# The order of two ScalarE jobs, normalise and magnitudes, in a fused convolution kernel on eight cores

## The edit

In ScalarE's part of a step the call of `normalise` for the strip two steps ahead moves in front of the call of `magnitudes` for the strip of this step. No instruction is added or taken away, and no other engine's program is touched.

```diff
                 squares(t)
                 first_and_fft_rows(n, t, k)
                 second_image(t)
-                magnitudes(t, k)
                 if t < STEPS - 2:
                     normalise(*place(t + 2))
+                magnitudes(t, k)
                 beside(2 * t + 1)
```

## The computation

```python
def _forward(x, ...):
    x_0, x_05, x_1 = (x[:, :C0], x[:, C0:C - C0], x[:, C - C0:])
    Y0 = _gate(_mlp(x_0.mean((2, 3)), ...), C0)
    x_0 = _group_conv(x_0, conv0_w[None] * Y0[..., None, None], conv0_b, 1)      # 3x3
    Fre = _frft2d(x_05, _frft_mat(H, alpha), _frft_mat(W, alpha))
    Mix = _group_conv(cat(Fre.real, Fre.imag), conv05_w * Y, conv05_b, 0)        # 1x1
    IFRFT = jnp.abs(_frft2d(Fre_out, _frft_mat(H, -alpha), _frft_mat(W, -alpha))) / (H * W)
    fre = jnp.fft.rfft2(x_1)                                                     # 1x1 mix, then back
    out = jnp.concatenate([x_0, IFRFT, x_1], axis=1)
    return conv_3x3(out, conv2_w) + conv2_b

x = x + _forward(_gn(x), ...)      # x is 16 x 96 x 128 x 128, float32; _gn is a group norm
```

## Where the time went without the edit

| | before |
|---|---|
| time, median of 3 runs | 463.36 us (461.15 to 509.6) |
| time of the profiled execution / its span | 458.34 us / 456.5 us |
| TensorE busy over the span | 404.7 us (89%) |
| VectorE, ScalarE, GpSimd busy | 358.4, 283.4, 154.5 us |
| TensorE busy in 180 to 280 us, in 280 to 380 us, in 380 to 440 us | 98.86, 94.54, 57.72 us |
| VectorE busy in 280 to 380 us | 82.28 us |
| ScalarE idle before the magnitudes, ended by GpSimd's sum | 5.0 us, 21 times |
| granted TensorE clock, mean of the slowest core | 0.975 of full speed |

### One profiled run, no edit

How to read it: one execution, slowest core, us unless ns; L and a number is a source line. 1 busy time by engine, 2 the same in 40 slices (tenths; PEclk the granted TensorE clock), 3 DMA queues, 4 the chain that set the end, 5 groups by cost and what they waited for, 6 DMA issues and landing times. The chain is left out here.

```text
span 456.5 us, 15478 instructions; the slowest of 8 cores (450.4 to 456.5 us)
## 1 busy us (share of the span) xinstructions
PE 404.7 (89%) x5974; PEld 295.9 (65%) x5974; DVE 358.4 (79%) x1031; ACT 283.4 (62%) x612; POOL 154.5 (34%) x181
## 2 busy tenths in 40 slices
PE   0475996978789999999999999899999899999996
PEld 0375996964467767766666766456776566556675
DVE  3774689837999778778588989688988788878865
ACT  1234675566766566576668778477777777676611
POOL 1101115200233234353326335235355443433650
PEclk9997998897999999999999999999999999999999
DMA  7898789576998756978699989988999989978777
GB/s 190 212 238 248 231 233 317 177 201 165 233 205 213 197 148 155 242 169 194 182 238 219 238 180 210 244 194 217 229 249 216 224 213 243 217 197 219 165 140 198
DMA packets 88382, 95.87 MB, mean 210 GB/s; under 512 B 9384, under 2 KB 72694, under 8 KB 88310
## 3 DMA queue, kind: packets, MB, share of 16 engines
q1 hardware_dynamic: 84486, 83.03, 69.0%
q0 software_dynamic: 3824, 11.87, 15.4%
HBM read 69.04 MB, written 25.82 MB: 208 GB/s over the span
## 5 line engine op out<-in xcount | busy, mean ns | idle before, releaser
L969 PE MATMUL bank<-tb,u 96*32 96x256 f32 x3456 | 201.7, 379 | 2.7 <-issue 2.7
L969 PEld LDWEIGHTS bank<-tb,u 96*32 96x32 f32 x3456 | 127.0, 109 | 62.7 <-issue 5.5
L924 PE MATMUL bank<-arena,cur_w 128*32 128x256 f32 x768 | 95.6, 380 | 9.5 <-ACT arena L1202 4.3
L1419 POOL TENSOR_TENSOR arena<-arena 128x256 f32<-128x256 f32 x64 | 51.2, 800 | 155.0 <-ACT arena L1211 110.6
L924 PEld LDWEIGHTS bank<-arena,cur_w 128*32 128x32 f32 x768 | 49.2, 109 | 39.4 <-ACT arena L1202 9.5
L1211 ACT ACTIVATE arena<-bank 128x512 f32<-128x512 f32 x64 | 38.2, 597 | 57.1 <-PE bank L933 56.7
L933 PE MATMUL bank<-arena,cur_freq 101*32 101x256 f32 x512 | 67.8, 382 | 0.0
L1407 POOL TENSOR_TENSOR xlo<-arena,xhi 128x256 fp32r<-128x256 f32 x32 | 24.4, 762 | 119.9 <-ACT xhi L1130 55.5
L1795 DVE SCALAR_TENSOR_TENSOR arena<-dr 96x256 f32<-96x256 f32 x65 | 34.6, 532 | 36.7 <-ACT dr L1266 35.7
L1257 ACT ACTIVATE dr<-bank,cur_bf 64x256 f32<-64x256 f32 x128 | 60.1, 470 | 1.4 <-PE bank L947 0.4
L1266 ACT ACTIVATE dr<-arena 32x256 f32<-32x256 f32 x128 | 52.9, 413 | 8.8 <-POOL arena L1419 5.0
(11 more groups left out here) (204 smaller groups left out, 719.1 us busy)
## 6 DMA issues: line engine op xcount, KB each, us to landing
out<-arena SPq DMA_DIRECT2D x24, 384.0 KB, 3.7
arena<-in_x POOLq DMA_DIRECT2D x23, 384.0 KB, 6.6
planes<-turn_planes SPq DMA_DIRECT2D x32, 256.0 KB, 3.6
arena<-in_x SPq DMA_DIRECT2D x32, 256.0 KB, 5.1
arena<-planes SPq DMA_DIRECT2D x32, 256.0 KB
arena<-in_x SPq DMA_DIRECT2D x63, 128.0 KB, 4.2
arena<-in_x SPq DMA_DIRECT2D x124, 64.0 KB, 4.5
arena<-planes SPq DMA_DIRECT2D x62, 128.0 KB, 5.3
```

What stands on the lines that cost most here:

```text
L924: last = mm(ps_c0[2 * odd * G:(2 * odd + 1) * G, 0:2 * N], cur_w0[n % 2][:, dw, odd, :], here[:, :, dw:dw + N], start=(dw == 0), stop=(dw ...
L969: last = mm(bank[j * G:(j + 1) * G, w * 2 * N:(w + 1) * 2 * N], u2[:, m, dw, third * G:(third + 1) * G], tb[:, g % 2, m, 2 * quarter:2 * q ...
L1419: pool.tensor_tensor(sq[:, 0, :], sq[:, 0, :], sq[:, 1, :], ALU.add).then_inc(sum_sb, 1)
```

## Timing with the edit

The edit cost 1.8% of the run time.

The changed kernel took 468.82 us (median of 6 runs, 465.97 to 510.35), the kernel before 460.83 us (median of 6 runs, 457.84 to 509.6). The ratio is 1.0175, with a 95% interval of 1.0128 to 1.0223: about 8 us slower. The profiled execution of the changed kernel took 468.4 us, with a span of 466.6 us.

A forecast was written before the change was run, and what follows sets the result against it. In the later two thirds, a ring from roots over windows and flips to TensorE was taken to be as long as TensorE's work; 10 us of delays less 3 us, added to 463.4 us, gave 470 us, range 462 to 475.

The forecast's parts named there:

- The ring and its place: Later two thirds of the loop: even-step roots start windows, then odd-step flips, then TensorE; waits as long as TensorE's work.
- The delay of the roots: Normalise, 0.60 us, in front of even-step roots delays them 0.45 us, reaching the flips once a pair of steps.
- Nothing is gained for TensorE: TensorE's eight waits laid to normalise, 4.3 us, are really for the flips; the strip is read two steps later.
- The rival: TensorE's 4.3 us of waits on normalise are real and the windows lose nothing: 459 us; no separate chance given.
- The sum: About 220 to 430 us: some 23 pairs at 0.45 us, 10 us, less 3 us, gives 7 us; earlier steps nothing.
- The 3 us taken off: Deduction from the 10 us for pairs that wait for something else or have a little slack left.

## Looking back

### Why the prediction was right in its total, and what it had missed

The main cause of the outcome: normalise, in front of the roots in even steps, starts VectorE's stretch of windows, folds and flips about half a microsecond later, and TensorE's next even step waits for these flips. With normalise ahead in even steps alone the kernel took 468.74 us, the whole loss, against 468.82 us for the change and 460.83 us for the kernel before; in odd steps alone it took 461.26 us. With the flips made a step earlier the changed order cost nothing: 457.72 us, beside 460.83 us for the same edit in the old order. The direction and the path were foretold; that the total came out so near was in part luck, as the last point shows.

- **The ring and its place.** The prediction said that from the end of the second image's transform on, a chain from the roots over windows and flips to TensorE is as long as TensorE's work, and that the earlier steps are bound by TensorE. It held: of the 8 us, 7.7 us arose between steps 18 and 63 (203.0 us before, 210.7 after). With the flips out of the chain steps 20 to 28 took 33.7 us in either order, against 35.2 before and 36.9 after. In steps 0 to 18 at most 1.3 us were lost, which the spread of the cores does not tell from none.
- **The delay of the roots, 0.45 us, once in every pair of steps.** The size held where VectorE had waited for the roots: the windows start 2.55 and 2.45 us behind the squares in steps 20 and 22 before and 3.00 us after. That it reaches TensorE once a pair did not hold. In steps 24 and 40 the flips had ended 0.7 and 1.8 us ahead of TensorE's next even step, and those pairs lost nothing of TensorE's time (9.07 us in either order). In most steps with transforms the roots are 0.6 us late, and a step there lasts 6.37 us both before and after: the delay is there and costs nothing.
- **Nothing is gained for TensorE.** The waits that the trace laid to normalise, 4.3 us, were read as waits for the flips. So they were: with normalise earlier, the waits ahead of TensorE's first convolutions grew from 9.5 to 16.6 us, and 15.0 us of them are laid to the flips. In seven of the eight waits normalise had ended 0.06 to 0.09 us behind the flips, and the profile lays a wait to whoever ended last; in the eighth it ended 0.34 us behind them. But TensorE started 0.36 to 0.39 us behind the flips in all eight, and the strip normalised there was one that it reads only a step later. The rival, 459 us by saving these waits, fell.
- **The sum, 23 pairs of steps at 0.45 us less 3 us, 7 us.** The total was right (8 us measured, 470 us predicted, 468.8 measured), but its even spread over the pairs was not. In the four pairs of steps from 20 to 28 the loss was 0, 0.79, -0.21 and 1.15 us, counted from ScalarE's squares (L1211) of one even step to those of the next, 1.7 us in all. The -0.21 is no gain: from start to start of TensorE's steps the pairs lost 0, 0.79, 0 and 0.94 us, and before, ScalarE was 0.21 us late for the squares of step 26. The missing term is VectorE's contention with GpSimd, which moves when VectorE's start moves. In the pair of 0.79 us (all sums here are counted from the squares) a delay of 0.55, a new collision of 0.54 (L1813, 0.82 us in place of 0.28) and a collision that is gone, 0.31 (L1795, 0.42 in place of 0.73), make 0.78. In the pair of 0 the delay of 0.46 is met by two collisions that are gone, 0.31 (L1795) and 0.14 (L1779, 0.69 in place of 0.83). In the pair of 1.15 a delay of 0.59 and a new collision of 0.54 make 1.13; with GpSimd's sum of that step cut to 16 columns 0.53 of it went away and the kernel took 465.44 us. Only this collision was tested by a run; the others are read from the timelines. New collisions (1.08 us in a round) and vanished ones (0.76) nearly cancel, and so the estimate that had neither came out near the truth by luck. The 3 us taken off were a guess too. Later rounds of eight steps lost between 0.4 and 2.4 us; those from steps 28 and 52, which lost least, had been the long ones before (37.2 and 36.6 us against 35.0 to 35.7), and what had lengthened them was not tested.

The vanished collision of 0.31 us is read from lines like these, the windows of step 36, each with GpSimd's addition of a folded result (L1367) in front. Before, VectorE starts inside it and is slow:

```profile
309.18 1.27 POOL L1367 TENSOR_TENSOR arena<-arena 128x512 f32<-128x512 f32 x1
310.00 0.73 DVE L1795 SCALAR_TENSOR_TENSOR arena<-dr 96x256 f32<-96x256 f32 x1 [1.17 <-ACT dr L1266]
```

After, it starts behind it, because the roots are late:

```profile
312.13 1.27 POOL L1367 TENSOR_TENSOR arena<-arena 128x512 f32<-128x512 f32 x1
...
313.41 0.42 DVE L1795 SCALAR_TENSOR_TENSOR arena<-dr 96x256 f32<-96x256 f32 x1 [1.62 <-ACT dr L1266]
```

### What to carry to other kernels

Filling an engine's idle time with later work is a gain only if the work behind it is not what another engine waits for; here 5.0 us of ScalarE's idle time were filled and 8 us of the kernel were lost. Of two jobs on an in-order engine, the one whose reader is waiting goes first, and the one read two steps later goes behind it. Where a ring of waits ties engines, look for the job in it that could leave the ring: here the flips, moved one step ahead, took the round of eight steps from 35.2 to 33.7 us, and only then was the order on ScalarE free; but the transfers must then keep up, or they become the next wait.

### What the runs showed of the hardware

- **An addition on GpSimd stops VectorE on SBUF.** VectorE's operation on two SBUF inputs took 0.82 us instead of 0.28 when GpSimd's addition of two SBUF tiles (0.74 us) had begun 0.07 us ahead of it, and it ended 0.15 us behind the addition. On the slowest core of the changed kernel this window or the next (L1812, L1813) met such an addition twelve times; the additions lasted 0.73 to 1.20 us, the windows 0.81 to 1.29 us, and each window ended 0.15 or 0.16 us behind its addition. So it stood still rather than ran slowly. A copy with one SBUF input was held too: the flips, 0.69 us alone, took 1.80 us when an addition of 1.27 us had begun 0.02 us ahead of them. An operation with one input from PSUM and one from SBUF kept its 0.41 us beside the same addition. The Trainium skill, "SBUF — State Buffer", section "Who interferes with whom", says that a VectorE instruction with two SBUF inputs contends with a GpSimd instruction that reads SBUF, that the later one blocks, and that one with at most one SBUF input, outside the modes that use both ports, is left alone. The windows agree with the first two points, VectorE being the later one each time, and the operation with a PSUM input agrees with the third; which mode the copy was in no row here shows. The prediction had not counted on any of this; a shift of half a microsecond changed which operations met.
- **After one stall, on one core, TensorE's clock fell.** In the profile after, TensorE of core 4 ended its work at 324.76 us and was idle until 326.50 us (1.74 us). It then worked without a break, and from about 328 us its granted clock fell to 0.50 of full speed, the 1.2 GHz level (columns: window, length, busy PE, PEld, DVE, ACT, POOL, granted clock, DMA share, GB/s):

```profile
326.00:328.00 2.00, 1.50 (x28) 0.91 (x32) 1.94 (x6) 0.98 (x3) 1.70 (x2) 0.98 0.92 228
328.00:330.00 2.00, 2.00 (x25) 0.98 (x20) 1.45 (x6) 0.00 (x0) 0.07 (x1) 0.50 0.59 141
330.00:332.00 2.00, 2.00 (x32) 1.08 (x28) 1.43 (x3) 0.13 (x1) 0.00 (x0) 0.67 0.86 164
```

A matmul of the first convolution took 0.63 us there and 0.38 us at the full level. Steps 36 to 44 took 40.5 us on that core and 37.4 us, the median, over all of them: 3.1 us more, where the stall was 1.74. It is a part of why this core was the slowest of that profile, not of the loss in the median of the cores. Other stalls of like length, 1.98 us ahead of step 44 on the same core, were followed by no such fall, and what decides it stays open here.
